# Value products of attention: the third key block with repeated media keys, eight matmuls per head for nine

## The diff under test

The third block is filled to 128 keys: its 77 media keys, 45 of them (media 32 to 76) once more, and 6 columns of zeros. The tokens are written with the repeat (`lnf`), so the value projection gives the repeated rows; GpSimd writes the repeated normalised probabilities (`prob`, columns 333 to 377). In the rows of the repeat one stationary tile then holds v_lo of the first 77 rows and v_hi of the repeated rows, so that one matmul against pt_hi gives v_lo·p_hi and, for 45 keys, v_hi·p_hi; the other operands are `v_mix` and the mixed third block of `pt_lo`, written by GpSimd. Every head has two matmuls for the third block and not three. VectorE takes one more remainder (`v_rest`, 32x512) behind the third block's v_lo of each half, and GpSimd has the new `mix_values` (two operations, heads 1 and 4 of a batch) and `mix_weights` (one 32x256 operation a head).

```diff
--- before.py
+++ after.py
@@
 ROW0 = HDR + 2 * DIM
 ROW1 = HDR + DIM
 FAR = 100000
+KALL = 3 * P
+LAP = 32
+AGAIN = MEDIA - LAP
+KTWO = KEYS + AGAIN
 
 
 def _wait(engine, sem, n):
@@
         rs = sb("rs", [P, 5, 3])
         mhalf = sb("mhalf", [P, 3])
         eps3 = sb("eps3", [P, 3])
-        lnf = sb("lnf", [P, FC, KPAD])
-        ln_hi = sb("ln_hi", [P, FC, KPAD], F32R)
-        ln_lo = sb("ln_lo", [P, FC, KPAD], F32R)
+        lnf = sb("lnf", [P, FC, KALL])
+        ln_hi = sb("ln_hi", [P, FC, KALL], F32R)
+        ln_lo = sb("ln_lo", [P, FC, KALL], F32R)
         q_hi = sb("q_hi", [P, 2, TOK], F32R)
         q_lo = sb("q_lo", [P, 2, TOK], F32R)
         k_hi = sb("k_hi", [P, 2, KPAD], F32R)
         k_lo = sb("k_lo", [P, 2, KPAD], F32R)
         v_hi = sb("v_hi", [P, 2, 3, 512], F32R)
         v_lo = sb("v_lo", [P, 2, 3, 512], F32R)
-        prob = sb("prob", [P, 2, TT, KPAD])
+        v_mix = sb("v_mix", [P, 2, 512], F32R)
+        v_rest = sb("v_rest", [LAP, 512])
+        marks = sb("marks", [P, 2])
+        prob = sb("prob", [P, 2, TT, KALL])
         nmax = sb("nmax", [P, 2, TT])
         rsum = sb("rsum", [P, 2, TT])
         rinv = sb("rinv", [P, 2, TT])
@@
         scored, max_ready, exp_ready, rinv_ready = sem("scored"), sem("max_ready"), sem("exp_ready"), sem("rinv_ready")
         norm0_ready, norm1_ready = sem("norm0_ready"), sem("norm1_ready")
         p_turned, pthi_ready, ptlo_ready = sem("p_turned"), sem("pthi_ready"), sem("ptlo_ready")
+        marked, vrest_ready, vmix_step, vmix_ready = sem("marked"), sem("vrest_ready"), sem("vmix_step"), sem("vmix_ready")
+        ptmix_ready, again_ready = sem("ptmix_ready"), sem("again_ready")
         attended, ohi_ready, olo_ready = sem("attended"), sem("ohi_ready"), sem("olo_ready")
         projected, xb_ready, x2_ready = sem("projected"), sem("xb_ready"), sem("x2_ready")
 
@@
                 pool.wait_ge(rstd_step, 6 * b + 6)
                 pool.tensor_tensor(rr, r1, sq, ALU.mult).then_inc(rstd_ready, 1)
 
+            def mark_rows():
+                pool.memset(marks[:, :], 1.0).then_inc(marked, 1)
+                pool.wait_ge(marked, 1)
+                pool.affine_select(out=marks[:, 0:1], in_=marks[:, 0:1], compare_op=ALU.is_gt, fill=0.0, base=MEDIA,
+                                   pattern=[[0, 1]], channel_multiplier=-1).then_inc(marked, 1)
+                pool.wait_ge(marked, 2)
+                pool.tensor_tensor(marks[:, 1:2], marks[:, 0:1], marks[:, 1:2], ALU.subtract).then_inc(marked, 1)
+
+            def mix_values(b, half):
+
+                n = 2 * b + half
+                pool.wait_ge(vrest_ready, n + 1)
+                pool.wait_ge(marked, 3)
+                pool.tensor_tensor(v_mix[:, half, :], v_hi[:, half, 2, :].bitcast(F32), marks[:, 0:1].to_broadcast([P, 512]),
+                                   ALU.mult).then_inc(vmix_step, 1)
+                pool.wait_ge(vmix_step, n + 1)
+                pool.tensor_tensor(v_mix[P - LAP:P, half, :], v_rest[:, :], marks[0:LAP, 0:1].to_broadcast([LAP, 512]),
+                                   ALU.mult).then_inc(vmix_ready, 1)
+                pool.wait_ge(vmix_ready, n + 1)
+
+            def mix_weights(s, par):
+
+                pool.wait_ge(norm0_ready, min(s + 2, STEPS) if isinstance(s, int) else s + 2)
+
+                pool.wait_ge(ptlo_ready, s + 1)
+                pool.wait_ge(marked, 3)
+                pool.tensor_tensor(pt_lo[P - LAP:P, par, 2 * TOK:3 * TOK], pt_hi[0:LAP, par, 2 * TOK:3 * TOK].bitcast(F32),
+                                   marks[0:LAP, 0:1].to_broadcast([LAP, TOK]), ALU.mult).then_inc(ptmix_ready, 1)
+                pool.wait_ge(ptmix_ready, s + 1)
+
             def step(b, h):
                 s = HEADS * b + h
+                if _live(s - 2, STEPS):
+                    mix_weights(s - 2, h % 2)
+                if not _live(s, STEPS):
+                    return
 
                 pool.wait_ge(rinv_ready, s + 1)
+                both = prob[:, h % 2, :, :]
+                pool.tensor_tensor(both[:, :, KEYS:KTWO], both[:, :, KEYS - AGAIN:KEYS],
+                                   rinv[:, h % 2, :].unsqueeze(2).to_broadcast([P, TT, AGAIN]), ALU.mult).then_inc(again_ready, 1)
+                pool.wait_ge(again_ready, s + 1)
                 pool.tensor_tensor(prob[:, h % 2, 0, 0:KEYS], prob[:, h % 2, 0, 0:KEYS],
                                    rinv[:, h % 2, 0:1].to_broadcast([P, KEYS]), ALU.mult).then_inc(norm0_ready, 1)
+                if h in (1, 4):
+                    pool.wait_ge(norm0_ready, s + 1)
+                    mix_values(b, h // 4)
                 if h == 2 and _live(b + 1, BATCH):
                     reciprocal_deviations(b + 1)
+                    pool.wait_ge(rstd_ready, b + 2)
                 if h == 4:
 
                     rows = x_all[:, bass.ds(TT * b, TT), :]
@@
                     pool.wait_ge(tg_ready, 2)
                     pool.tensor_tensor(rows, rows, tgbo[:, :].unsqueeze(1).to_broadcast([P, TT, DIM]),
                                        ALU.add).then_inc(xb_ready, 1)
+                    pool.wait_ge(xb_ready, b + 1)
 
             def split_lo(n):
                 pool.wait_ge(whi_ready, n + 1)
                 pool.tensor_tensor(piece(w_lo, n), piece(raw, n), piece(w_hi, n).bitcast(F32),
                                    ALU.subtract).then_inc(wlo_pool, 1)
+                pool.wait_ge(wlo_pool, POOL_LO.index(n) + 1)
 
             reciprocal_deviations(0)
+            mark_rows()
             for h in range(HEADS):
                 step(0, h)
                 for n in POOL_LO_AT.get(h, ()):
@@
                     step(b, h)
             for h in range(HEADS):
                 step(BATCH - 1, h)
+            for h in range(2):
+                step(BATCH, h)
 
         @block.scalar
         def _(act):
@@
                                scale=gb[:, 0, c:c + 1]).then_inc(tok_scaled, 1)
                 act.activation(lnf[:, c, TOK:KEYS], bank[:, TOK:KEYS], ACT.Identity, bias=gb[:, 3, c:c + 1],
                                scale=gb[:, 2, c:c + 1]).then_inc(tok_scaled, 1)
+                act.activation(lnf[:, c, KEYS:KTWO], bank[:, KEYS - AGAIN:KEYS], ACT.Identity, bias=gb[:, 3, c:c + 1],
+                               scale=gb[:, 2, c:c + 1]).then_inc(tok_scaled, 1)
 
             def tokens_hi(b):
-                act.wait_ge(tok_scaled, 2 * FC * (b + 1))
+                act.wait_ge(tok_scaled, 3 * FC * (b + 1))
                 _wait(act, qk_projected, 2 * HEADS * b)
                 _wait(act, v_projected, VGROUPS * b)
                 act.activation(ln_hi[:, :, :], lnf[:, :, :], ACT.Copy).then_inc(lnhi_ready, 1)
@@
                 half, j = divmod(g, 3)
                 act.wait_ge(v_projected, VGROUPS * b + g + 1)
                 _wait(act, attended, HEADS * b - 4 + 4 * half)
-                rows = P if j < 2 else MEDIA
-                act.activation(v_hi[0:rows, half, j, :], ps_v[0:rows, :], ACT.Copy).then_inc(vhi_ready, 1)
+                act.activation(v_hi[:, half, j, :], ps_v[:, :], ACT.Copy).then_inc(vhi_ready, 1)
 
             def exponentials(s, h, i):
                 act.wait_ge(max_ready, 2 * s + i + 1)
@@
                 act.activation(piece(w_hi, n), piece(raw, n), ACT.Copy,
                                scale=SCALE if PIECES[n][0] == 0 else 1.0).then_inc(whi_ready, 1)
 
-            act.wait_ge(const_ready, 2)
+            act.wait_ge(const_ready, 3)
             split_hi(0)
             for c, bank in enumerate((ps_v, ps_k)):
                 turned_tokens(0, c, bank)
@@
         @block.vector
         def _(dve):
             dve.memset(mv[:, :, :], 1.0).then_inc(bn_ready, 1)
-            dve.memset(lnf[:, :, KEYS:KPAD], 0.0).then_inc(const_ready, 1)
+            dve.memset(lnf[:, :, KTWO:KALL], 0.0).then_inc(const_ready, 1)
+            dve.memset(prob[:, :, :, KTWO:KALL], 0.0).then_inc(const_ready, 1)
             dve.memset(ps_t[:, :], 0.0).then_inc(const_ready, 1)
 
             def latents(b, i):
@@
 
             def v_piece(b, g):
                 half, j = divmod(g, 3)
-                rows = P if j < 2 else MEDIA
+                if j == 2:
+                    _wait(dve, vmix_ready, 2 * b + half)
+                    if isinstance(b, int) and b == 0 and half == 0:
+                        dve.wait_ge(marked, 3)
                 dve.wait_ge(vhi_ready, VGROUPS * b + g + 1)
-                dve.tensor_tensor(v_lo[0:rows, half, j, :], ps_v[0:rows, :], v_hi[0:rows, half, j, :].bitcast(F32),
-                                  ALU.subtract).then_inc(vlo_ready, 1)
+                if j < 2:
+                    dve.tensor_tensor(v_lo[:, half, j, :], ps_v[:, :], v_hi[:, half, j, :].bitcast(F32),
+                                      ALU.subtract).then_inc(vlo_ready, 1)
+                else:
+
+                    dve.scalar_tensor_tensor(out=v_lo[:, half, j, :], in0=v_hi[:, half, j, :].bitcast(F32), scalar=marks[:, 1:2],
```

(39 more changed lines are left out.)

## What the kernel has to compute

```python
def layernorm(x, g, b): ...          # over the 256 features, eps 1e-5
xn = layernorm(ctx_1024, gamma_media, beta_media)   # 16 x 77 x 256, the media rows
ln = layernorm(plain_layernorm(x), gamma_lat, beta_lat)   # 16 x 256 x 256
q = ln @ Wq + bq
kv_input = concatenate([xn, ln], axis=1)            # 333 keys
k, v = split(kv_input @ Wkv + bkv, 2)
# 8 heads of 128
sim = einsum('bhid,bhjd->bhij', q * 128 ** -0.5, k)
attn = softmax(sim)
out = einsum('bhij,bhjd->bhid', attn, v)
x = x + tanh(g_xattn) * (out @ Wo + bo)
x = x + tanh(g_ffn) * ffn(layernorm(x))             # 8 experts, 2 per token, and a shared one
```

## Baseline

| | |
|---|---|
| median of 3 runs | 1143.43 us (1142.86 to 1145.61) |
| the profiled execution | 1147.13 us, span 1145.4 us |
| TensorE busy | 990.2 us, 86% |
| VectorE busy | 777.3 us, 68% |
| ScalarE busy | 630.5 us, 55% |
| GpSimd busy | 338.2 us, 30% |
| mean granted TensorE clock | 0.941 of full speed |
| GpSimd normalisation, 128x333 (L252) | x128, 743 ns each |
| probability transposes, all blocks (L675) | x768, 272 ns each |

### Its profile

How to read it: one execution, slowest core, us unless ns; L and a number is a source line. 1 busy time by engine, 2 the same in 40 slices (tenths; PEclk the granted TensorE clock), 3 DMA queues, 4 the chain that set the end, 5 groups by cost and what they waited for, 6 DMA issues and landing times. The chain is left out here.

```text
span 1145.4 us, 23691 instructions
## 1 busy us (share of the span) xinstructions
PE 990.2 (86%) x7048; PEld 938.3 (82%) x7048; DVE 777.3 (68%) x1793; ACT 630.5 (55%) x1526; POOL 338.2 (30%) x457
## 2 busy tenths in 40 slices
PE   5899999999999999999999999999685431877773
PEld 4899999999999999999999999999585421877673
DVE  5777778777777777777777777777465550554552
ACT  4766665666656666666666656566463200444331
POOL 2512212122111212212121221211417664444453
PEclk9999999999999999999999999999787765999897
DMA  9410000000000000000000000000302234764661
GB/s 298 106 29 4 1 3 0 3 3 0 3 0 3 3 0 3 0 3 0 3 3 0 3 0 3 0 0 2 119 31 112 112 125 165 233 186 118 205 195 36
DMA packets 45567, 60.41 MB, mean 53 GB/s; under 512 B 8155, under 2 KB 32719, under 8 KB 45520
## 3 DMA queue, kind: packets, MB, share of 16 engines
q1 hardware_dynamic: 37296, 38.59, 11.8%
q0 software_dynamic: 7936, 21.12, 4.9%
q10 hardware_dynamic: 288, 0.13, 0.0%
HBM read 34.49 MB, written 27.43 MB: 54 GB/s over the span
## 5 line engine op out<-in xcount | busy, mean ns | idle before, releaser
L252 POOL TENSOR_TENSOR prob<-prob,rinv 128x333 f32<-128x333 f32 x128 | 95.1, 743 | 620.3 <-DVE rinv L493 620.3
L327 ACT ACTIVATE prob<-ps_s,nmax 128x333 f32<-128x333 f32 x256 | 137.6, 537 | 69.7 <-DVE nmax L463 68.3
L463 DVE TENSOR_REDUCE nmax<-ps_s 128x1 f32<-128x333 f32 x256 | 127.7, 500 | 57.3 <-PE ps_s L579 53.1
L337 ACT ACTIVATE o_hi<-ps_qa,vecs 128x256 fp32r<-128x256 f32 x127 | 60.4, 476 | 129.2 <-PE ps_qa L579 129.2
L507 DVE TENSOR_TENSOR pt_lo<-ps_t,pt_hi 128x768 fp32r<-128x768 f32 x128 | 122.2, 954 | 4.4 <-ACT pt_hi L354 4.4
L443 DVE SCALAR_TENSOR_TENSOR k_lo<-ps_k,vecs,k_hi 128x334 fp32r<-128x334 f32 x128 | 72.4, 566 | 76.7 <-ACT k_hi L309 76.7
L579 PE MATMUL ps_qa<-pt_hi,v_hi 128*128 128x256 f32 x381 | 108.5, 285 | 0.6 <-issue 0.6
L354 ACT ACTIVATE pt_hi<-ps_t 128x768 fp32r<-128x768 f32 x128 | 104.2, 814 | 4.1 <-PE ps_t L675 4.1
L579 PE MATMUL ps_qa<-pt_hi,v_lo 128*128 128x256 f32 x381 | 106.3, 279 | 0.0
L579 PE MATMUL ps_qa<-pt_lo,v_hi 128*128 128x256 f32 x381 | 106.3, 279 | 0.0
L675 PE MATMUL ps_t<-ident,prob 128*128 128x128 f32 (+1 forms) x768 | 104.9, 272 | 1.2 <-DVE pt_lo L507 1.2
(11 more groups left out here) (240 smaller groups left out, 3175.2 us busy)
## 6 DMA issues: line engine op xcount, KB each, us to landing
rows<-by_first SPq DMA_DIRECT2D x40, 258.0 KB
rows<-by_second SPq DMA_DIRECT2D x40, 130.0 KB
rows<-half_done SPq DMA_DIRECT2D x40, 128.0 KB
x_all<-in_x_dram SPq DMA_DIRECT2D x1, 3584.0 KB, 17.6
by_first<-empty SPq DMA_DIRECT2D x8, 258.0 KB, 3.6
raw<-in_L_xattn_Wkv_dram SPq DMA_DIRECT2D x4, 512.0 KB, 7.4
ctx_in<-in_ctx_dram SPq DMA_DIRECT2D x16, 77.0 KB
by_second<-empty SPq DMA_DIRECT2D x8, 130.0 KB, 3.3
```

What stands on the lines that cost most here:

```text
L252: pool.tensor_tensor(prob[:, h % 2, 0, 0:KEYS], prob[:, h % 2, 0, 0:KEYS], rinv[:, h % 2, 0:1].to_broadcast([P, KEYS]), ALU.mult).then_inc ...
L327: act.activation(prob[:, h % 2, i, 0:KEYS], ps_s[i][:, 0:KEYS], ACT.Exp, bias=nmax[:, h % 2, i:i + 1], accum_out=rsum[:, h % 2, i:i + 1]). ...
L337: act.activation(o_hi[:, (h - 3) % 2, :], av(s - 3)[:, TOK:2 * TOK], ACT.Identity, bias=bkv[:, HEADS + hh:HEADS + hh + 1]).then_inc(ohi_re ...
L463: dve.tensor_reduce(nmax[:, h % 2, i:i + 1], ps_s[i][:, 0:KEYS], AX.X, ALU.max, negate=True).then_inc(max_ready, 1)
```

## Forecast, written ahead of the run

The prediction took TensorE to bound the kernel through attention: 1143.4 - 15.0 (removed matmuls) + 6 (head 5 delay) + 1 (filling and draining) = 1135.4 us; it predicted 1135.5 us, range 1128 to 1142.

## Measured

The kernel now needs 5.2% more time.

The changed kernel takes 1202.13 us (1197.77 to 1205.85, 9 runs) against 1143.02 us (10 runs) of the kernel before: ratio 1.0516, 95% interval 1.0496 to 1.0535. It is 59 us slower, where 8 us faster was forecast.

A forecast was written before the change was run, and what follows sets the result against it.

The forecast's parts named there:

- TensorE bounds attention, one matmul a head is worth 0.1175 us, 15 us in all: Attention: TensorE busy 299.33 of 300 us; removing one 256-column matmul in each of 128 heads saves 15.0 us.
- The wider transposes cost nothing: Third block's transposes: growing from 77 to 128 columns charged nothing, as they already take 273 ns against a 272 ns mean.
- Head 5 is the critical spot, and VectorE passes its delay on: Head 5: VectorE, gapless from v_lo of head 4 to the maximum, delays q_lo from 401.06 to about 401.75.
- the price of the new remainder: VectorE, behind v_lo of head 4: the extra remainder takes about as long as v_lo, 0.69 us, having the same 512 columns.
- The value product, which waits for q_lo and starts at 401.56, loses 0.3 to 0.45 us, some 6 us in all: Head 5: value product waiting for later q_lo loses about 0.3 to 0.45 us, some 6 us over 15 or 16 batches.
- GpSimd's two operations are "done about 0.3 us before the value product wants them": GpSimd: two 512-column operations, about 1.2 us each, ahead of the addition and one head's weights, finish about 0.3 us early.
- The way to the other side: Head 4: late GpSimd chain holds last value matmul and VectorE over 1 us more per batch, about 1152 us; slower 0.11.
- Filling and draining cost about 1 us: Pipeline start and end: filling and draining add about 1 us.

## Afterwards

### Why the prediction was wrong

Main cause: the change put two GpSimd operations (1.0 to 1.2 us each) beside three VectorE operations that normalise the next batch's tokens, and these took 2.62 us for 1.05 us; and 0.67 us more VectorE work stands ahead of them. Behind them VectorE takes the previous value product's output (`o_lo`) out of the bank that the Q projection needs, so TensorE's step from the last K matmul to the first Q matmul in head 5 went from 0.41 to 2.84 us in 14 of the 16 batches (1.54 us in the first), 35 us in all. With the GpSimd operations moved to the next head the step was 1.26 us, and the kernel took 1168.1 us for 1202.1. The rest of the loss: the granted clock of TensorE that fell behind some of these pauses, 10 us, short pauses in heads 3 and 7, 14 us, and a later first batch, 4 us; the removed matmuls gave 15 us back.

- *TensorE bounds attention, one matmul a head is worth 0.1175 us, 15 us in all.* Right in kind and nearly in size: heads without a pause took 6.24 to 6.26 us from K projection to K projection for 6.34 to 6.40. But nothing of it reached the end. With the second pair of GpSimd operations in the next head, the repeated probabilities left out and the new remainder cut to 8 columns in the second half, the kernel only came level (ratio 0.9997): 5 us in the first batch, 5 us in heads 5 and 7 and 2.5 us at the token transposes were left.
- *The wider transposes cost nothing.* Right: 278 ns on average for 273, with matmuls at the lower clock in that average; with the GpSimd pair moved, where the clock stayed at full speed, they took 272 ns.
- *Head 5 is the critical spot, and VectorE passes its delay on.* Right, and so is the price of the new remainder, about 0.69 us (it took 0.67 us): taken for 8 columns and not 512 in the second half, it shortened TensorE's step by 0.60 us.
- *The value product, which waits for q_lo and starts at 401.56, loses 0.3 to 0.45 us, some 6 us in all.* This step failed twice, and the forecast with it. The wait that binds first is that of the Q projection for o_lo, 2.5 us earlier in the head. It could be read before the change: the first Q matmul of head 5 came 0.41 us after the last K matmul, 0.15 in other heads, and o_lo ended at 398.92, just before it at 399.07. So there was no slack to take off the 0.69 us, as the prediction did. And VectorE's old operations were kept at their old durations, where three of them went from 1.05 to 2.62 us.
- *GpSimd's two operations are "done about 0.3 us before the value product wants them".* Its deadline was right: past 60 us TensorE never waits for `v_mix`, which they write. What was not asked is what runs beside them. The held ones of VectorE's `z` operations, the three that normalise, end 0.1 to 0.2 us after the GpSimd operation that they overlap (425.57 + 1.21 = 426.78, and the second `z` ends at 426.92). Two such operations alone, added to the kernel before, made it 9 us slower without any wait on them. The Trainium skill has a mechanism that fits, in "SBUF — State Buffer", section "Who interferes with whom": VectorE in a mode that uses both port pairs and GpSimd share one pair, whoever issues first has it for the whole instruction, and "Issue order, not op shape, decides who blocks." That the `z` operations run in such a mode no run here shows. The trace agrees with the rest: the first `z`, started 0.15 us before GpSimd, ran in its 0.4 us; those behind it took 1.18 and 1.19 us. In the kernel before with the two operations added, the second `z` too was through in 0.40 us and only the third was held (1.13 us), with GpSimd's first operation 0.16 us behind the first `z`; why the order differed there is open.
- *The way to the other side: the GpSimd chain of head 4 holds the last value matmul and, through the new wait of the second normalisation, VectorE, 1152 us.* The sign was right, and the new wait did cost time, but in other heads; the last value matmul was not held. The normalisation did go from 0.42 to 0.84 us, because the new wait starts it together with GpSimd's and no longer half a microsecond behind it; without the repeat and its wait the kernel took 1177.5 us for 1202.1, through heads 3 and 7 (0.50 and 0.64 us back to 0.15 and 0.23, 12 us) and the clock (10 us).
- *Not in the prediction at all: the granted clock.* After a pause of 2.5 us it fell to half, 1.2 GHz, for 3.4 us in every second batch, about 10 us in all. With the GpSimd pair moved and the pause at 1.0 us it never fell past 60 us. With the repeat left out and the pause still 2.5 us it did not fall either, so the pause alone is not the condition; that stays open.
- *Filling and draining cost about 1 us.* 4.3 us: in the first batch the output projection waits for a weight remainder that GpSimd makes, and GpSimd got new work ahead of it.

### What to carry to other kernels

Before work goes to an engine that looks idle (GpSimd was busy 30% here), list what the other engines do in the same microseconds. GpSimd operations beside VectorE operations that read and write SBUF alone can triple the latter (0.40 us to 1.18 us here), and no wait names GpSimd then: the row of the profile only grows longer. VectorE operations that read PSUM were not lengthened: beside the pair of head 1 (406.45 to 408.61 us) the two maxima took 0.51 and 0.49 us, as without it. And look for the tightest wait of the bounding engine by its distances between starts: one that already stretched (0.41 us for 0.15) passed on the delays here in full, even though the engine counted as 99.8% busy.

### What the runs showed of the hardware

- A VectorE operation that was held shows as busy, not as waiting: `z` 128x256 took 0.40 us free and 1.18 us held, with no idle time in front.
- Fewer partitions did not make an operation much cheaper: 32x512 took 1.04 us on GpSimd, as 128x512 did, and 0.67 us on VectorE (128x512: 0.69 us).
- Two kernels with the same 2.5 us pauses of TensorE had different clocks: in one the granted clock halved in seven stretches, in the other in none past 65 us.
